# Row sums on ScalarE and a later row chain in the third layer; a new order at the border and the end of the heads in the fourth

**Profiler page.** One profiled execution on the slowest core, in us unless ns is written; L12 is line 12 of the kernel. 1 busy time (PEld: TensorE's weight loads), 2 busy tenths in 40 slices (PEclk: granted clock), 3 DMA queues, 4 the chain that ended last, 5 costly groups with the idle time before them and its releaser, 6 DMA issues. The chain is left out here.

```text
span 2256.0 us, 45404 instructions
## 1 busy us (share of the span) xinstructions
PE 2172.2 (96%) x17873; PEld 1438.5 (64%) x17873; DVE 1755.0 (78%) x3659; ACT 1034.5 (46%) x1362; POOL 293.0 (13%) x72
## 2 busy tenths in 40 slices
PE   8999999999999999999999999799997999999996
PEld 3544456444444444444666666588886999999996
DVE  8888885666666666667766676688887899999997
ACT  5443444000000000001556565334375999999995
POOL 0000000000000000000000000000000476665562
PEclk9999999999999999999999999899998999999998
DMA  9878882000000000101766666233351030221211
GB/s 341 274 238 281 252 266 93 29 10 11 19 10 10 19 10 21 36 0 36 215 206 211 207 209 210 74 91 102 92 183 53 20 96 30 75 78 45 82 38 39
DMA packets 206717, 243.17 MB, mean 108 GB/s; under 512 B 10602, under 2 KB 171692, under 8 KB 206508
## 3 DMA queue, kind: packets, MB, share of 16 engines
q1 hardware_dynamic: 206508, 240.46, 33.7%
HBM read 206.80 MB, written 33.62 MB: 107 GB/s over the span
## 5 line engine op out<-in xcount | busy, mean ns | idle before, releaser
L1093 DVE SCALAR_TENSOR_TENSOR acc<-ps,NN,acc 128x256 f32<-128x256 f32 x992 | 426.5, 479 | 194.3 <-PE ps L1127 167.4
L1967 PE MATMUL ps<-V,m_pos 128*128 128x130 f16 x4096 | 481.5, 219 | 24.0 <-DVE m_neg L1799 24.0
L1216 ACT ACTIVATE step<-s_bc,s_less 128x1024 int8<-128x1024 f32 x452 | 475.1, 1134 | 14.9 <-DVE m_neg L1799 13.4
L1969 PE MATMUL ps<-V,m_neg 128*128 128x130 f16 x4096 | 481.1, 221 | 0.0
L1967 PEld LDWEIGHTS ps<-V,m_pos 128*128 128x128 fp8e5 x4096 | 402.0, 98 | 32.9 <-DVE m_neg L1799 32.9
L1969 PEld LDWEIGHTS ps<-V,m_neg 128*128 128x128 fp8e5 x4096 | 392.6, 96 | 0.0
L1127 PE MATMUL ps<-w2hi,HT_hi 128*128 128x512 f16 x1024 | 388.1, 379 | 0.8 <-PEq L272 0.8
L1127 PE MATMUL ps<-w2hi,HT_lo 128*128 128x512 f16 x1024 | 388.1, 379 | 0.0
L1127 PE MATMUL ps<-w2lo,HT_hi 128*128 128x512 f16 x1024 | 388.1, 379 | 0.0
L1712 POOL TENSOR_SCALAR step<-s_bc,s_less 128x1024 int8<-128x1024 f32 x60 | 291.8, 4864 | 489.5 <-DVE m_neg L1799 489.5
L986 PE MATMUL ps<-S,hi 128*128 128x512 f16 x992 | 327.1, 381 | 5.2 <-DVE lo L822 5.2
(11 more groups left out here) (220 smaller groups left out, 2501.9 us busy)
## 6 DMA issues: line engine op xcount, KB each, us to landing
raw<-in_adj_t SPq DMA_DIRECT2D x256, 512.0 KB, 4.8
mask<-m SPq DMA_DIRECT2D x64, 256.0 KB, 5.4
raw<-mask SPq DMA_DIRECT2D x128, 128.0 KB, 2.1
M<-mask SPq DMA_DIRECT2D x32, 512.0 KB, 4.9
w2raw<-in_w SPq DMA_DIRECT2D x32, 256.0 KB, 2.8
xr<-x SPq DMA_DIRECT2D x32, 256.0 KB, 5.5
x<-xn SPq DMA_DIRECT2D x32, 256.0 KB, 4.8
s_bc<-s_rows SPq DMA_DIRECT2D x16, 512.0 KB, 4.0
```

Source lines behind the costliest of these rows:

```text
L1093: dve.scalar_tensor_tensor(acc[:, n], ps[:, n % 8, k * D:(k + 1) * D], weight, acc[:, n], ALU.mult, ALU.add).then_inc(chain, 1)
L1216: return act.activation(net.step[:, g % AHEAD, :, j], net.s_bc[:, h % 2].rearrange("p (r i) -> p r i", i=RB), ACT.Sign, bias=net.s_less[:, ...
L1967: pe.matmul(ps[:, t, 0:W2], m_pos[:, slot, t // 2, j, part].bitcast(F8), V[:, jt, h, 0].rearrange("p q f -> p (q f)"), start=go, stop=stop)
L1969: return pe.matmul(ps[:, t, W2:2 * W2], m_neg[:, slot, t // 2, j, part].bitcast(F8), V[:, jt, h, 1].rearrange("p q f -> p (q f)"), start=F ...
```

**Starting point.**

| what | value |
|---|---|
| median of 3 runs | 2259.24 us (2258.98 to 2259.56) |
| the profiled execution | 2257.76 us, span 2256.0 us |
| busy over the span | PE 96%, DVE 78%, ACT 46%, POOL 13% |
| third layer, 1535 to 1570 us | PE 34.05 of 35 us, DVE 30.74, ACT 16.46 |
| third layer, 1675 to 1712 us | PE 34.71 of 37 us, DVE 29.60, ACT 25.51 |
| heads, 1900 to 2000 us | PE 95.80 of 100 us, DVE 97.51, ACT 96.74 |
| heads, 2100 to 2200 us | PE 96.33 of 100 us, DVE 97.13, ACT 97.82 |
| end, 2242 to 2256 us | PE 0 of 14 us, DVE 8.30, ACT 2.37 |

**Task.**

```python
def _L2_gnn_ref(node_feats, Ahat, w, w_a, a):
    h_prime = node_feats @ w
    h_reduced = h_prime @ w_a
    f_src = (h_reduced @ a[:ATTN_DIM]).squeeze(-1)
    f_dst = (h_reduced @ a[ATTN_DIM:]).squeeze(-1)
    e = f_src[:, None] + f_dst[None, :]
    masked_e = jnp.where(Ahat > 0, e, NEG_INF)
    attn_scores = jax.nn.softmax(masked_e, axis=-1)
    return jax.nn.relu(attn_scores @ h_prime)

def _L3_gnn_ref(x, adj, W, a):
    Wh = jnp.einsum('nd,hdo->nho', x, W)
    s_i = jnp.einsum('nho,ho->nh', Wh, a[:, :fo, 0])
    s_j = jnp.einsum('nho,ho->nh', Wh, a[:, fo:, 0])
    e = jax.nn.leaky_relu(s_i[:, None, :] + s_j[None, :, :], NEG_SLOPE)
    mask = (adj_sl != 0)[:, :, None]
    attention = jax.nn.softmax(jnp.where(mask, e, -jnp.inf), axis=1)
    return jnp.einsum('ijh,jho->iho', attention, Wh).reshape(n, h * fo)

x = _layernorm(x + _L2_gnn_ref(...), axis=-1)
x = _layernorm(x + _L3_gnn_ref(...), axis=-1)
```

**Modification.** In the third layer the two relu operations of the row sums go from VectorE to ScalarE (`leave`, a semaphore `left`). The row chain of the block before moves: sums from chunk 2 to 3, residual and statistics to 4, root and normalization from 5 to 6, transposes from 4 to 6, and the rounding of the turned tiles and the projection from chunks 6 and 7 to chunks 0 and 1 of the block after next. In the heads, `leave` of the head before moves from behind quad 0's masks to between quad 1's (the second's) positive and negative masks. The last head runs its last two quads tile half by tile half, and the row work of that head goes by halves.

```diff
-    SUMS, RESID, STATS, ROOT, APPLY = 1 + TB, 1, 2 * TB, 5, TB
+    SUMS, RESID, STATS, ROOT, APPLY = 1, 1, 2 * TB, 5, TB
...
+            def leave(b):
+
+                act.wait_ge(chain, b * E + 1)
+                for t in range(TB):
+                    act.activation(y[:, t], ps[:, b % 2 * TB + t, 0:D], ACT.Relu, scale=r0[:, t:t + 1]).then_inc(left, 1)
...
-                    if k == 4 and b:
+                    if k == 3 and b:
+                        leave(b - 1)
+                    if k == 5 and b:
                         deviation(b - 1)
...
-                    if k == 7 and b:
-                        turned_hi(b - 1)
+                    if k == 0 and b >= 2:
+                        turned_hi(b - 2)
...
+            turned_hi(nb - 2)
             for part in range(2):
                 pair_products(net, act, nb // 2 - 2, 1, part)
+            leave(nb - 1)
             projection(nb - 2)
...
                 c.step(dve.reciprocal(r0[:], ps[:, at:at + TB, D]))
-                c.join()
-                for t in range(TB):
-                    c.step(dve.tensor_scalar(y[:, t], ps[:, at + t, 0:D], r0[:, t:t + 1], 0.0, ALU.mult, ALU.max))
...
+                dve.wait_ge(left, TB * (b + 1))
...
-                    if k == 2 and b:
+                    if k == 3 and b:
                         sums(b - 1)
+                    if k == 4 and b:
                         residual(b - 1)
-                    if k == 3 and b:
                         statistics(b - 1)
...
-                    if k == 4 and b >= 3 and b % 2:
+                    if k == 5 and b >= 3 and b % 2:
                         dve.wait_ge(scored, b - 1)
...
-                    if k in (1, 4) and b >= 4 and b % 2 == 0:
-                        pair_lo(net, dve, b // 2 - 2, k // 4)
-                    if k == 5 and b:
+                    if k in (2, 7) and b >= 4 and b % 2 == 0:
+                        pair_lo(net, dve, b // 2 - 2, k // 7)
+                    if k == 6 and b:
                         root(b - 1)
                         apply(b - 1)
-                    if k == 7 and b:
-                        turned_lo(b - 1)
+                    if k == 1 and b >= 2:
+                        turned_lo(b - 2)
...
-                    at_least(pe, chain, (b - 2) * E + AT_RESID)
+                    at_least(pe, left, (b - 1) * TB)
...
-                    if k == 4 and b:
+                    if k == 6 and b:
                         turn(b - 1)
...
-                    if k == 6 and b:
+                    if k == 1 and b >= 2:
                         pe.wait_ge(wlo_ready, 2)
-                        project_block(b - 1)
+                        project_block(b - 2)
+            project_block(nb - 2)
             turn(nb - 1)
             project_block(nb - 1)
...
                 last.then_inc(pos_ready, 1)
+                if k == 1 and n:
+                    leave(n - 1)
                 dve.scalar_tensor_tensor(
                     words(m_neg[:, slot]), words(step[:, g % AHEAD]), net.full[:].bitcast(U32), words(M[:, k]),
                     ALU.bitwise_xor, ALU.bitwise_and).then_inc(neg_ready, 1)
...
-                        if k == 0:
-                            leave(n - 1)
...
+            for part in range(PARTS):
+                t = slice(part * PT, (part + 1) * PT)
+                sums = ps[:, t, 0:2 * W2].rearrange("p t (s q f) -> p t s q f", s=2, q=2)
+                c = Steps(dve, halves, part * HALF)
+                dve.wait_ge(tail_low, part + 1)
+                c.step(dve.tensor_tensor(u[:, t], u[:, t], sums[:, :, :, 0], ALU.add))
...
+                for tt in range(t.start, t.stop):
+                    dve.bn_stats(stats[:, tt], x[:, tt]).then_inc(chain, 1)
+            moments(b)
+            root(b)
+            norm_tail(b, range(IT // 2))
...
+                    if n == end and k >= nq - 2:
+                        continue
...
+            for part in range(PARTS):
+                for t in range(part * PT, (part + 1) * PT):
+                    for k in (nq - 2, nq - 1):
+                        for j in range(QJ):
+                            last = cell(H - 1, k, t, j, slot=(end * nq + k) % SLOTS, stop=k == nq - 1 and j == QJ - 1)
+                last.then_inc(part_done, 1)
```

More of the change, by code:

```diff
@@ L1272, in stage_softmax @@
          resident, scored, ones_ready, wa_ready, first_top, first_turned, tops,
-         rows_turned, rows_ready, rows_out) = sems(
+         rows_turned, rows_ready, rows_out, left) = sems(
             ctx, nc, "s", "w a3 whi wlo mask pe sd chain turned xhi projected resident scored ones wa "
-                          "ftop fturn tops rturn rrows rout")
+                          "ftop fturn tops rturn rrows rout left")
         blk = ctx.enter_context(nc.Block())
@@ L1357, in _ @@
                         act.wait_ge(resident, b - 1)
[L1358 to L1362, removed]
+                    if k in (6, 7) and b >= 3 and b % 2:
+                        pair_products(net, act, b // 2 - 1, 0, k - 6)
+                        if k == 7:
+                            pair_hi(net, act, b // 2 - 1, 0)
                     if k == 5 and b == ROWS_AT:
@@ L1509, in _ @@
                             .then_inc(first_top, 1)
-                    if k == 6 and b == 2:
+                    if k == 7 and b == 2:
                         first_max()
@@ L1517, in _ @@
                         pair_scores(net, dve, Steps(dve, net.parts_ready, q * PAIR_STEPS), q)
-                    if k in (1, 4) and b >= 4 and b % 2 == 0:
-                        pair_lo(net, dve, b // 2 - 2, k // 4)
-                    if k == 5 and b:
+                    if k in (2, 7) and b >= 4 and b % 2 == 0:
+                        pair_lo(net, dve, b // 2 - 2, k // 7)
+                    if k == 6 and b:
                         root(b - 1)
                         apply(b - 1)
-                    if k == 7 and b:
-                        turned_lo(b - 1)
+                    if k == 1 and b >= 2:
+                        turned_lo(b - 2)
             end = nb - 1
+            turned_lo(end - 1)
             sums(end)
@@ L1642, in stage_attend @@
     NORM = 2 * IT + 6
+    HALF = 6
     QLAST = nt // (2 * TB) - 1
@@ L1647, in stage_attend @@
          top_done, top_turned, rows_turned, rows_ready, rows_out, levels, factors, factor_ready, tail_low,
-         tail_normed) = sems(
+         tail_normed, halves) = sems(
             ctx, nc, "t", "x own pos neg pe part left joined chain sd normed oout top ttop rturn rows rout levels "
-                          "fac facr tlow tnorm")
+                          "fac facr tlow tnorm half")
         blk = ctx.enter_context(nc.Block())
@@ L1808, in leave @@
                     sums = ps[:, t, 0:2 * W2].rearrange("p t (s q f) -> p t s q f", s=2, q=2)
[L1809 to L1815, removed]
+                    dve.wait_ge(part_done, n * PARTS + part + 1)
+                    dve.tensor_reduce(u[:, t], sums.rearrange("p t s q f -> p t s f q"), AX.X, ALU.add)\
+                        .then_inc(left, 1)
             def factor(n, b, h):
@@ L1950, in _ @@
                             root(b - 1)
[L1951 to L1959, removed]
+            b = nib - 1
+            x = xblk[b % XB]
+            dve.wait_ge(joined, end * JOINS)
+            for part in range(PARTS):
[4 more added lines that the diff above has]
+                c.step(dve.tensor_tensor(u[:, t], u[:, t], sums[:, :, :, 0], ALU.add))
+                c.join()
+                c.step(dve.tensor_tensor(u[:, t, 1], u[:, t, 1], net.bq[:, b * IT + t.start:b * IT + t.stop, H - 1:H]
+                                         .broadcast_to([P, PT, FH]), ALU.mult))
+                c.join()
+                c.step(dve.tensor_tensor(u[:, t, 0], u[:, t, 0], u[:, t, 1], ALU.add))
+                c.join()
+                c.step(dve.reciprocal(rd[:, t], u[:, t, 0, FO]))
+                c.join()
+                c.step(dve.tensor_tensor(u[:, t, 1, 0:FO], u[:, t, 0, 0:FO],
+                                         rd[:, t].rearrange("p (t o) -> p t o", o=1).broadcast_to([P, PT, FO]),
+                                         ALU.mult))
+                c.join()
+                c.step(dve.tensor_tensor(x[:, t, D - FO:D], x[:, t, D - FO:D], u[:, t, 1, 0:FO], ALU.add))
+                c.join()
+                assert c.n == HALF
+                for tt in range(t.start, t.stop):
[3 more added lines that the diff above has]
+            norm_tail(b, range(IT // 2))
         @blk.tensor
```

**Outcome.** The kernel needs nearly the same time, 0.36% less.

The changed kernel took 2251.1 us (median of 7 runs, 2250.25 to 2252.26) against 2259.24 us before (7 runs). The ratio is 0.9964, with a 95% interval from 0.9954 to 0.9975: 8.1 us less, and 5.6 to 10.4 us by the interval. The forecast was 2251.5 us. The two profiled executions took 2257.76 and 2251.57 us, so their traces differ by 6.2 us and not by 8.1.

What follows compares the result with a forecast made beforehand. It took TensorE as nearly full in the third layer and ScalarE as capping the heads, where three engines are some 97% busy. Terms -0.5, -7.5 and -0.5 sum to -8.5 us, shaded to 2251.5 us for ScalarE's limit; range 2243 to 2258.

Steps and rivals of the forecast that it cites:

- -0.5 us in the third layer: Third layer, TensorE nearly full: about 5.5 us gained and 5 us given back, net -0.5.
- -7.5 in the heads: Heads: quad 1's positive masks put first cover nearly all of VectorE's 15.3 us wait; about half gained, -7.5 us.
- -0.5 at the end: Kernel's end: half-sized operations save 3 us, TensorE ends about 2.5 us later, net -0.5.
- ScalarE as the cap: Heads: ScalarE waited only 13.4 us for masks, so it limits the gain to about half the wait, -7.5 us.
- about half: Heads: share of VectorE's 15.3 us wait for TensorE expected to come off, -7.5 us.
- a later first half of the sums: Heads: the second limit beside ScalarE, together holding the gain to about half the wait, -7.5 us.
- 5.5 us gained in the loop: Third layer: about 4 us of transposes' waits removed, and a projection of about 1.6 us moved behind the last chunk.
- 5 given back at its end: Third layer's last block: exponentials start some 5 us later, so ScalarE's 3.94 us of products and last row sums end later.
- 3 us saved in the chain after the matmuls: End: half-sized operations, first half hidden under TensorE, cut last sums to moments from 7.3 to about 4.3 us.
- 2.5 us lost: End: both last chunks start only when the last masks are done, so TensorE ends about 2.5 us later.
- The rival: Third layer's last four blocks: ScalarE turns late, stage loses 5 us, heads give 2, 2262 us; slower given 0.08.

**Why the prediction was right.**

The prediction was a sum of three terms for three places, -0.5 us in the third layer, -7.5 in the heads and -0.5 at the end. The total was met (2251.5 forecast, 2251.1 measured), and so was the place of the gain and what makes it. The traces give -1.3, -7.1 and +1.0: the end had the wrong sign. The main reason given for the size of the heads' gain, ScalarE as the cap, is not borne out, and "about half" was a guess, so that 7.5 came so close is in part luck.

**Main cause of the outcome: the head border.** In the heads of the kernel before, VectorE, ScalarE and TensorE were all about 97% busy, and VectorE lost 15.3 us in 27 waits for TensorE's last tiles before it could take the sums. The change puts the positive masks of the second quad into that wait. With this reordering alone the kernel took 2251.64 us against 2259.09, 7.4 us less by the medians, ratio 0.9972 (0.9962 to 0.9982); the whole change gave 8.1. In the trace of the whole change the wait fell to 0.5 us and the heads, up to the last masks, shrank by 7.1 us. The forecast was 7.5.

**Why half of the wait and not all of it.** The forecast named two reasons: ScalarE's load as the cap, and a later first half of the sums. The second is seen: TensorE now waits 11.5 us at 14 borders for the sums, while its waits for negative masks fell from 24.0 to 11.4 us. A part of the 11.5 is something that the forecast did not have: VectorE's positive masks wait 4.0 us for steps of GpSimd, 3.6 of it once, and there TensorE idled 3.6 us and its granted clock was 0.66 over the ten microseconds from 1836. The first reason is not borne out. ScalarE was busy 98.8 to 100 of each 100 us after, but VectorE was busy 99.7 to 99.9. In the chain of releases from 1780 to 2200 us ScalarE's steps held 15% before and nothing after, where VectorE's masks and row work hold over 70%. When 6.2 us of VectorE's work were left out of the heads, the time stayed (2251.34 us), and the trace of the heads shrank by 2.5 us at most. But VectorE did not wait more either: its positive masks took 5.4 us longer, since 42 of them took over 1.2 us and not 32 (28 in the kernel before). So what VectorE saved came back as slower masks, and with the chain this fits VectorE as the cap better than ScalarE. No run took work off ScalarE or GpSimd, so which engine sets the pace after the change is not shown.

**Third layer.** The forecast was 5.5 us gained in the loop and 5 given back at its end. Measured: 6.6 and 5.3 in the traces, and with this part alone 2257.67 against 2259.09 us, ratio 0.9994 (0.9985 to 1.0003), which may be no change. The loop lost the transposes' waits of 4.2 us and the last projection (1.7 us) with a wait of 1.5 us ahead of it, which the forecast had not counted; a wait of 0.7 us for a scaled mask is new. The reason given for the loss at the end was only partly right. It said that ScalarE's exponentials and 3.94 us of products come later and the last row sums stand behind them. They do: `y` was done at 1718.40 as before, though the last chunk ended 5.4 us earlier. But VectorE's reciprocal, which must come first, was itself 2.8 us behind the last chunk, as it stood behind the rounding of the turned tiles. And with 14 of the 16 products left out, only 0.8 us came back, as the square root then stood behind the transfer of the moved projection. That projection was put at 1.6 us. It follows 2.7 us of idle TensorE and runs at a granted clock of 0.5 for most of its length, 2.8 us instead of 1.7.

**The end: the step that missed.** The forecast had 3 us saved in the chain after the matmuls and 2.5 us lost as TensorE waits for both quads' masks, net 0.5 gained. The trace gave a loss of 1.0 us: the chain from the second half's sums to the moments fell by 2.4, not 3, from 7.28 to 4.85; TensorE ended 2.9 us later after the last masks (7.7 instead of 4.8); and the second half waited 0.6 us more, behind the first half's chain on VectorE (1.23 us from TensorE's end to the second sums, 0.67 before). All three terms missed by about half a microsecond the same way. The last had been put at nothing: an operation on half the columns took 0.43 us where the whole took 0.70, so two halves keep VectorE for 0.86, and the first half's chain was not fully hidden under TensorE. With the new end alone the kernel was 2.5 us slower (2261.61 us, ratio 1.0002 to 1.002), and its trace shows TensorE idle for 3.0 us and then at half the clock. With TensorE's old order put back into the full change, and the row work still by halves, the time was 2250.55 us, the same ratio of 0.9964. Its last masks and its moments were 13.29 us apart, against 12.97 in the kernel with the new head border alone and 12.77 in the kernel before: in these traces the two half chains on VectorE are the limit, and the halves gain nothing.

**The rival.** The strongest way to a slower kernel was that the fourth layer's first steps, also made by ScalarE in the last four blocks of the third layer, would make ScalarE turn the tiles late and stall TensorE, while ScalarE caps the heads. It did not come: the heads gave 7 us and not 2, and the loop of the third layer came out 6.6 us shorter. TensorE was busy 33.08 of 35 us from 1675 to 1710 us, against 32.71 before. Only behind the last chunk was such a stall seen: TensorE idled 2.7 us there until the turned tiles were rounded.

**What to carry to other kernels.**

Where three engines are all near full, look for the small gaps of the one that feeds the others, and put work that is ready into them: 27 waits of some 0.6 us at the head borders were worth 7 us here, with no work taken away. Here only about half of the 15.3 us of waits came off: new waits appeared at TensorE, and some of VectorE's masks grew slower. That an engine is full does not make it the cap: see also whether the chain of releases runs through it, and whether work taken off an engine comes back as waits or as slower operations. When a chain is spread over later steps of a loop, the loop's end pays for it: sum the work that moves behind the last iteration in each engine's program order, and take the idle TensorE ahead of it into account. Splitting a tail into halves, as tried here, lost time; look first whether the halves' extra operations are covered, and whether an engine is made to wait for more inputs before it starts.

**What the runs showed of the hardware.**

- TensorE's clock at short idle times. At the end of the heads, the granted clock read 0.5 for over three microseconds after TensorE had idled 3.0 us, in the kernel with the new end alone. After 2.1 us in the same place it stayed at 1.00 in the full change, but read 0.5 from 2227 us on in the kernel that left out the products. After 2.7 us behind the third layer it fell. TensorE had been busy nearly without a gap before each. So the same wait of 2.1 us left the clock alone in one trace and halved it in another, and there the end took 1.6 us longer (15.4 us from the last masks to the moments, 13.8 in the full change). The Trainium skill, "TensorE: Matmul & The Clock Gate", Part 1, says that the clock is one of two levels, 1.2 and 2.4 GHz, and falls after idle time; the rows agree, with a matmul started every 0.11 us at 0.5 and every 0.06 us at 1.00.
- VectorE's masks beside GpSimd. Four positive masks took 1.66 us in most quads and about 2.44 us in some, where one of the four took about 1.3 us and not 0.48; in the changed kernel such a set ran from 1911.92 to 1914.37 us while a GpSimd step ran from 1911.57 to 1915.89, and the negative masks after it began at 1914.29, inside that step, and took their usual 1.27 us. The Trainium skill, "SBUF — State Buffer", section "SBUF: two separate sides", says that VectorE's operations with two inputs in SBUF and GpSimd's that read SBUF share a port pair, which one of them holds for a whole instruction. The case shows a slower set beside GpSimd, but not a stop for the length of its step, as the profile draws it (GpSimd's spans are rough there).
- An operation of half the columns is not half as long: 0.43 us for 128x260 against 0.70 us for 128x520 on VectorE.
